# A row panel kept in the ring between two passes over an adjacency matrix, and a diagonal added by TensorE

## The edit

The row panel 7 that HOP1 loads last stays in the ring: its pull reads the slots of HOP1 and covers all eight squares, so no column pull takes row 7. The turned square (7,7) stays in its tile slot for HOP2. HOP2 runs row 4 first, with (7,7) between its squares, and row 4 sums in `pe_far`. Squares of HOP2 may use tile slots between the last turn of HOP1 and the next turn. The `+ z` is now made of four small matmuls with the identity per row panel, and VectorE's `raise_diagonal` is gone.

```diff
-ROW_ORDER = {HOP1: range(PANELS), HOP2: (0, 7, 1, 6, 2, 5, 3, 4), ...
+ROW_ORDER = {HOP1: range(PANELS), HOP2: (7, 4, 0, 5, 1, 6, 2, 3), ...
@@ columns
+    if stage == HOP2 and i == 4:
+        return list(range(i, PANELS))
@@
-HOP2_LIST = squares(HOP2)
+HOP2_LIST = squares(HOP2)[1:PANELS - 4] + squares(HOP2)[:1] + squares(HOP2)[PANELS - 4:]
+LAST_ROWS_AT = 1
-PULL_AFTER = {0: 7, 7: 7, 1: 6, 6: 7, 2: 6, 5: 7, 3: 6}
+PULL_AFTER = {7: 4, 4: 7, 0: 7, 5: 7, 1: 6, 6: 7, 2: 7}
-EARLY_SUMS = {0: 7, 1: 6}
+EARLY_SUMS = {7: 4, 1: 6}
@@ pulls, column_pulls
-    return [(PULL, i, c) for c in range(QUARTERS - 1, i // 2 - 1, -1)]
+    return [(PULL, i, c) for c in range(QUARTERS - 1, (i // 2 if i < PANELS - 1 else 0) - 1, -1)]
-    return [(COLUMN, c, r) for r in range(PANELS - 1, 2 * c + 1, -1)]
+    return [(COLUMN, c, r) for r in range(PANELS - 2, 2 * c + 1, -1)]
@@ loads_of
+SAME = (PANELS - 1, PANELS - 1)
-        return halves(PULL, i, c)
+        return halves(HOP1 if i == PANELS - 1 else PULL, i, c)
+    if item == (HOP2,) + SAME:
+        return []
@@ places
+        if square[0] == HOP2:
+            t = min(between, key=lambda t: between[t][0])
+            if between[t][0] < gone[s] and LOAD_LAST[square][0] < TURN_AT[next_turn[t]]:
+                loads[RING + t] += 1
+                slot[square], count[square], after[square] = RING + t, loads[RING + t], between[t][1]
+                between[t] = LOAD_LAST[square][0], square
+                held[next_turn[t]] = square
+                continue
@@ is_far
-    return is_fused(stage, i, k) or stage == CHEB3 and ...
+    return is_fused(stage, i, k) or stage == HOP2 and i == 4 or stage == CHEB3 and ...
@@ TensorE
+            def own_rows(i, bank):
+                for b in range(PB):
+                    pe.matmul(bank[side(i), b * P:(b + 1) * P], z[:, i * PB + b, :], ident[:, :], start=False, stop=False)
@@ pull_row
-                    if item == pulls(i)[-1]:
-                        pe.wait_ge(diagonal_raised, ROW_ORDER[HOP2].index(i) + 1)
+                        if m == 0 and item[2] == i // 2:
+                            own_rows(i, bank)
@@ order behind HOP2
             pull_column(column_pulls(2))
-            pull_column(column_pulls(1)[:-1])
+            hop2_rows(ROW_ORDER[HOP2][-1])
+            for j in late_pulls():
+                pull_row(j)
+            pull_column(column_pulls(1))
             pull_row(ROW_ORDER[HOP2][-1])
-            pull_column(column_pulls(1)[-1:])
+            pull_column(column_pulls(0)[:1])
             pulled_rows(6)
-            pull_column(column_pulls(0)[:1])
+            pull_column(column_pulls(0)[1:2])
             pulled_rows(5)
-            pull_column(column_pulls(0)[1:3])
+            pull_column(column_pulls(0)[2:3])
             pulled_rows(4)
-            pull_column(column_pulls(0)[3:5])
+            pull_column(column_pulls(0)[3:4])
             pulled_rows(3)
-            pull_column(column_pulls(0)[5:])
+            pull_column(column_pulls(0)[4:])
@@ VectorE
-            def raise_diagonal(i):
-                for half, load in enumerate(halves(PULL, i, i // 2)):
-                    ...
-                    ins = dve.tensor_tensor(own, own, ident[:, :].unsqueeze(1).to_broadcast([P, 2, P]), ALU.add)
-                ins.then_inc(diagonal_raised, 1)
```

More of the change, by code:

```diff
@@ L48 @@
 S_EVEN, S_ODD, S_C2 = range(3)
-ROW_ORDER = {HOP1: range(PANELS), HOP2: (0, 7, 1, 6, 2, 5, 3, 4), CHEB1: range(PANELS - 1, -1, -1),
+ROW_ORDER = {HOP1: range(PANELS), HOP2: (7, 4, 0, 5, 1, 6, 2, 3), CHEB1: range(PANELS - 1, -1, -1),
              CHEB2: range(PANELS), CHEB3: (1, 7, 0, 6, 5, 2, 4, 3)}
@@ L160, in sequence @@
             seq += pulls(i)
+    seq += column_pulls(2)
     for i in late_pulls():
         seq += pulls(i)
-    seq += column_pulls(2) + column_pulls(1)[:-1] + pulls(ROW_ORDER[HOP2][-1]) + column_pulls(1)[-1:]
+    seq += column_pulls(1) + pulls(ROW_ORDER[HOP2][-1])
     seq += column_pulls(0) + belows(6) + belows(5) + belows(4) + belows(3) + belows(2) + belows(1) + belows(0)
@@ L224, in load_times @@
 def load_times():
-    first, last, before = {}, {}, -1
+    first, last, turn_at, before = {}, {}, {}, -1
     for place, item in enumerate(SEQUENCE):
@@ L230, in load_times @@
         if item in TURN_NO:
-            at = before - 0.5
+            at = turn_at[item] = before - 0.5
         if item not in PULL_NO:
@@ L237, in load_times @@
                 last[square] = at, item
-    return first, last
-LOAD_FIRST, LOAD_LAST = load_times()
+    return first, last, turn_at
+LOAD_FIRST, LOAD_LAST, TURN_AT = load_times()
 LOAD_LIST = sorted(LOAD_FIRST, key=lambda s: LOAD_FIRST[s])
@@ L249, in places @@
 def places():
-    slot, count, after = {}, {}, {}
+    slot, count, after, held = {}, {}, {}, {}
     holder = [None] * SLOTS
@@ L255, in places @@
     gone = [-2] * RING + [None] * TILES
+    between, next_turn = {}, {}
     for square in TURN_LIST:
-        holder[RING + tile_slot(square)] = ("tile", square)
-        gone[RING + tile_slot(square)] = SEQUENCE.index(square)
+        t = tile_slot(square)
+        holder[RING + t] = ("tile", square)
+        gone[RING + t] = SEQUENCE.index(square)
+        if square[0] == HOP1:
+            between[t] = gone[RING + t], ("tile", square)
+        else:
+            next_turn.setdefault(t, square)
+    t = tile_slot((HOP1,) + SAME)
+    held[next_turn[t]] = (HOP2,) + SAME
+    del between[t]
     for square in LOAD_LIST:
@@ L266, in places @@
         gone[s] = LOAD_LAST[square][0]
-    return slot, count, after
-SLOT, LOADS, AFTER = places()
+    return slot, count, after, held
+SLOT, LOADS, AFTER, HELD = places()
 def turn_banks():
@@ L306, in is_far @@
 def is_far(stage, i, k):
-    return is_fused(stage, i, k) or stage == CHEB3 and ROW_ORDER[CHEB3].index(i) % 2 == 1
+    return is_fused(stage, i, k) or stage == HOP2 and i == 4 or stage == CHEB3 and ROW_ORDER[CHEB3].index(i) % 2 == 1
 def sum_order():
@@ L346, in bank_order @@
     for p, (_, i, k) in enumerate(HOP2_LIST):
-        if p == 0:
+        if p == LAST_ROWS_AT:
             rows.append(("hop1", PANELS - 1))
@@ L494, in build @@
         z_ready = sem("z_ready")
-        diagonal_raised = sem("diagonal_raised")
         pull_joined = sem("pull_joined")
@@ L575, in lying @@
                 return slot_of(SLOT[square])[:, m, :]
+            if stage == PULL and i == PANELS - 1:
+                stage = HOP1
             start = SLOT[PULL if stage == HOP2 else stage, i, k // 2, m // 2] * TILE + (2 * (m % 2) + k % 2) * PANEL
@@ L579, in tile_of @@
         def tile_of(square):
+            if square == (HOP2,) + SAME:
+                square = (HOP1,) + SAME
             return slot_of(RING + tile_slot(square) if square in TURN_NO else SLOT[square])
@@ L784, in await_tile @@
                 if square not in TURN_NO:
-                    have(square)
+                    for load in loads_of(square):
+                        have(load)
                 else:
@@ L859, in pull_column @@
                     _, c, r = item
-                    if r == PANELS - 1:
+                    if r == PANELS - 2:
                         pe.wait_ge(evacuated, PB * len(TURN_LIST))
@@ L868, in pull_column @@
                             ins = pe.matmul(bank_of(item)[side(k), :], z[:, r * PB + m, :], lying((COLUMN, r, k), m),
-                                            start=(r == PANELS - 1 and m == 0), stop=(r == 2 * c + 2 and m == PB - 1))
+                                            start=(r == PANELS - 2 and m == 0), stop=(r == 2 * c + 2 and m == PB - 1))
                     ins.then_inc(pulled, 1)
@@ L938, in _ @@
                     pull_row(j)
-            for j in late_pulls():
-                pull_row(j)
-            hop2_rows(ROW_ORDER[HOP2][-1])
             def pulled_rows(k):
@@ L1142, in evacuate @@
                     need(act, stored[tile_slot(square)], 16 * SAVES[before])
+                    if square in HELD:
+                        act.wait_ge(multiplied, MULT_NO[HELD[square]] + 1)
                 for b in range(PB):
@@ L1148, in evacuate @@
                                    accum_out=total if square[0] == HOP1 else None).then_inc(evacuated, 1)
-                    if b == 1 and n:
+                    if b == 1 and n and n != PANELS * PANELS:
                         save(n - 1)
@@ L1166, in take_halves @@
             def take_halves(stage, i):
-                half = sum_side(stage, i)
-                act.wait_ge(multiplied, LAST_OF[stage, i, False] + 1)
+                half, far = sum_side(stage, i), is_far(stage, i, i)
+                act.wait_ge(multiplied, LAST_OF[stage, i, far] + 1)
                 await_sums(act, stage, i)
                 other = flip_side(stage, i)
-                act.activation(half_of(stage, i), pe_near[:, :], ACT.Copy).then_inc(near_taken, 1)
-                act.wait_ge(near_taken, NEAR_NO[stage, i] + 1)
+                if far:
```

(20 more changed lines are left out.)

## The program it belongs to

```python
# layer 0, two hops
for k in range(2):
    agg = adj @ x
    x = tanh(concatenate([agg, x], axis=1) @ W[k])
# layer 1, GCN
deg = adj.sum(axis=0) + 1.0
z = rsqrt(deg)[:, None] * (x @ W)
out = relu(rsqrt(deg)[:, None] * (adj.T @ z + z) + b)
# layer 2, Chebyshev: three products with L = adj
terms = [x, L @ x]
for _ in range(2, 4):
    terms.append(2.0 * (L @ terms[-1]) - terms[-2])
# layer 3, attention over adj: per row its largest entries decide
```

## Where the time went without the edit

| what | value |
|---|---|
| median of 3 runs | 1038.04 us (1033.14 to 1038.56) |
| profiled execution | 1040.49 us, span 1038.7 us |
| TensorE busy | 915.3 us (88%) |
| VectorE busy | 474.3 us (46%) |
| ScalarE busy | 257.6 us (25%) |
| HBM read, written | 306.64 MB, 69.21 MB |

### One profiled run, no edit

The page is one execution under the profiler, slowest core; times in us unless marked ns, Lnnn a source line. Parts: engine busy times, 40 slices in busy tenths (PEclk is TensorE's granted clock), DMA queues, the critical chain, the costliest instruction groups (busy, mean ns, idle before and its releaser), DMA issues.

```text
span 1038.7 us, 11851 instructions
## 1 busy us (share of the span) xinstructions
PE 915.3 (88%) x4274; PEld 454.2 (44%) x4274; DVE 474.3 (46%) x1283; ACT 257.6 (25%) x701; POOL 73.9 (7%) x88
## 2 busy tenths in 40 slices
PE   5899999999999799988878899999999999999600
PEld 3566666666664433333223453444444444344300
DVE  6697666655641515253315663433114311255545
ACT  3476656556453312121000130100000000000000
POOL 4000000000000000000000001112102200000073
PEclk9899999999999999999999999999999999999855
DMA  9999999999999979999999998999988998997022
GB/s 294 398 414 419 420 419 421 421 425 421 422 425 419 360 291 414 418 415 417 409 409 413 420 410 345 421 422 409 352 322 328 370 357 318 359 422 282 17 37 45
DMA packets 83870, 376.68 MB, mean 363 GB/s; under 512 B 19360, under 2 KB 19424, under 8 KB 55904
## 3 DMA queue, kind: packets, MB, share of 16 engines
q1 hardware_dynamic: 70624, 298.86, 72.8%
q10 hardware_dynamic: 9216, 67.11, 15.4%
q0 software_dynamic: 3968, 9.90, 3.2%
HBM read 306.64 MB, written 69.21 MB: 362 GB/s over the span
## 4 chain that ended last, share of the span: by engine, by line
PE 72%; DMA 17%; DVE 4%; POOL 3%; issue 3%; SPq 1%; ACT 0%; POOLq 0%; DVEq 0%; ACTq 0%
PE pe_far L806 28%; PE pe_near L809 17%; DMA arena<-in_adj_dram 11%; PE pe_turn L779 10%; DMA arena<-turned_scratch 6%; PE pe_rows L892 4%; POOL vectors L752 3%; PE pe_more L779 3%; PE pe_far L809 2%; PE pe_turn L833 2%; PE pe_far L852 2%; PE pe_near L833 2%; PE pe_flip L885 1%; PE pe_more L852 1%; PE pe_rows L1063 1%
## 5 line engine op out<-in xcount | busy, mean ns | idle before, releaser
L806 PE MATMUL pe_far<-arena,vectors 128*128 128x512 f32 x672 | 295.7, 593 | 0.6 <-DVE vectors L1605 0.5
L809 PE MATMUL pe_near<-arena,vectors 128*64 128x512 f32 x880 | 210.3, 605 | 8.4 <-ACT half_sums L1172 5.0
L806 PEld LDWEIGHTS pe_far<-arena,vectors 128*128 128x128 f32 x672 | 124.4, 190 | 142.5 <-issue 141.4
L1345 DVE MAX8 top<-arena 128x8 f32<-128x512 f32 x256 | 158.3, 680 | 55.1 <-DMA arena<-in_adj_dram 53.6
L1147 ACT ACTIVATE arena<-pe_turn 128x512 f32<-128x512 f32 x240 | 137.3, 595 | 147.7 <-PE pe_turn L779 146.4
L779 PE MATMUL pe_turn<-ident,arena 128*128 128x128 f32 x960 | 127.0, 285 | 22.4 <-DMA arena<-in_adj_dram 12.2
L779 PEld LDWEIGHTS pe_turn<-ident,arena 128*128 128x128 f32 x960 | 111.8, 146 | 63.8 <-issue 48.5
L809 PEld LDWEIGHTS pe_near<-arena,vectors 128*64 128x64 f32 x880 | 55.6, 137 | 111.3 <-issue 82.0
L742 POOL DMA_INDIRECT pulled_sums<-in_adj_dram,cut_no_u x32 | 30.5, 952 | 795.9 <-DVE vectors L1337 606.1
L1592 DVE TENSOR_TENSOR sums<-pe_far,sums 64x512 f32<-64x512 f32 x14 | 9.6, 683 | 150.0 <-PE pe_far L806 150.0
L868 PE MATMUL pe_turn<-arena,vectors 128*64 128x512 f32 x192 | 43.8, 597 | 11.7 <-DMA arena<-in_adj_dram 11.7
(11 more groups left out here) (181 smaller groups left out, 676.5 us busy)
## 6 DMA issues: line engine op xcount, KB each, us to landing
arena<-turned_scratch SPq DMA_DIRECT2D x154, 1024.0 KB, 11.0
arena<-in_adj_dram SPq DMA_DIRECT2D x128, 1024.0 KB, 18.9
turned_scratch<-arena ACTq DMA_DIRECT2D x64, 1024.0 KB, 8.2
vectors<-in_x_dram SPq DMA_DIRECT2D x8, 128.0 KB, 13.0
feats_scratch<-below SPq DMA_DIRECT2D x8, 128.0 KB, 4.0
out_dram<-shared SPq DMA_DIRECT2D x4, 256.0 KB, 2.6
pulled_sums<-in_adj_dram,cut_no_u POOLq DMA_INDIRECT x32, 7.2
vectors<-feats_scratch,neighbour_u POOLq DMA_INDIRECT x32, 2.5
```

The costliest lines, as they stand in the source:

```text
L806: ins = pe.matmul(bank[:, :], vectors[:, k * PB + b, slot:slot + 2, :].rearrange("p a f -> p (a f)"), tile, start=(first and b == 0), stop ...
L809: ins = pe.matmul(bank[side(b), :], vectors[:, k * PB + b, slot, :], tile, start=(first and b < 2), stop=(last and b >= 2))
L1345: ins = dve.max(top8[:, m, :], lying(square, m))
```

## Measured

Run time went down by 1.1%.

| what | before | after |
|---|---|---|
| median | 1036.62 us (5 runs, 1033.14 to 1038.56) | 1025.11 us (5 runs, 1024.00 to 1026.52) |
| ratio | | 0.9894, 95% interval 0.9869 to 0.9919 |
| profiled execution, its span | 1040.49, 1038.7 us | 1024.00, 1022.2 us |
| HBM read | 306.64 MB | 297.21 MB |

The kernel became 11 us faster by the ratio (1.06% of 1036.6 us). The forecast was 1022 us, 1010 to 1034 us. The two profiled executions differ by 16.5 us, more than the medians do; the last experiment shows where.

A forecast was written before the change was run, and what follows sets the result against it. The prediction took transfers, more than TensorE, to bound the kernel between the hops and the column pulls' end: 22.5 us saved less about 8 for held slots, plus 2 for the hole, giving 1022 us, range 1010 to 1034 us.

The forecast's parts named there:

- Transfers bound the stretch: Between the hops and the end of the column pulls, transfers bind the kernel more than TensorE; DMA nearly always fully busy.
- 22.5 us for the bytes: Dropping panel 7's eight natural loads and square (7,7), 9.4 MB at 420 GB/s, saves about 22.5 us of DMA.
- Holding eight ring slots would cost 6 to 10 us of idle transfers: Until the first pull, eight early squares pass through two ring slots and freed tile slots: 6 to 10 us idle transfers.
- Three column steps go, and the last panel's pulls work with data that is there: In the pulls, three column steps of 5.12 us for 3.65 us of work go; panel 7's pulls move ahead.
- The diagonal: 8.7 us of waits against 4 us of small matmuls: In the pulls, 8.7 us of raised-diagonal waits go; 32 small matmuls of about 0.13 us each, 4 us, replace them.
- 2 us more from the stop of TensorE ahead of 361 us: Filling some of TensorE's 5.0 us hole before the turns at 361 us, with its slow clock, gives 2 us more.
- What is won before 640 us stays won: Behind 640 us TensorE is nearly full, so time won before it is kept to the end.
- The way to the slower side: Held slots starve TensorE before the first pull, clock falls, 22 us used up: 1042 us; chance of slower 0.07.

The follow-up runs named there:

- the last experiment: The kernel before, unchanged, traced a second time: 1035.28 us, span 1033.5 us.

## Afterwards

### Why the prediction was right, and where its sum was off

The forecast was 1022 us with a range of 1010 to 1034 us, and the kernel took 1025.11 us. The main cause is the one that it named: in the stretch from the end of the first hop (303 us) to the end of the column pulls the transfers set the pace, and the change loads 9.4 MB less. Shown by adding the same 9.4 MB back as loads that nobody uses, with order, slots and TensorE's work untouched: 20.2 us slower than the changed kernel (ratio to before 1.0089 against 0.9894). With only panel 7's squares loaded again, and the load ring no longer held for them, the kernel took 1032.44 us (ratio 0.9966): 7.5 of the 11 us went.

The sum was off by more than the time shows. It gave 16.5 us of gain (22.5 for the bytes, less 8 for the held slots, and 2 for a stop of TensorE), and 11 were measured. The time missed by only 3 us in part by luck: the median of before was 1038.04 us from three runs when the forecast was made, and is 1036.62 us from five.

- **Transfers bound the stretch.** Right. The kernel before moves 407 GB/s over 262 us of it, 106.6 MB, in its second trace; the kernel after 393 GB/s over 251.5 us, 98.8 MB. At 407 GB/s those would take 242.8 us: the bytes save 19.2 us and the lower rate gives 8.7 us back. The Trainium skill, in "DMA: Bandwidth & Descriptors", under the bandwidths measured from HBM to SBUF, has 425 GB/s for a 16 MB load. The windows of 20 us with a full share show 404 to 426 GB/s here, but for one of 386, loads and stores together, so the trace comes near it.
- **22.5 us for the bytes.** A little high: the 9.4 MB of unused loads cost 20.2 us, 2.14 us per MB. They made the stretch 20.7 us longer and its rate rose from 393 to 397 GB/s, so a part of them found transfer time that had been idle.
- **Holding eight ring slots would cost 6 to 10 us of idle transfers; the sum took 8.** Right in kind, small in size. The shares of 0.76 and 0.70 between 300 and 340 us are 11.6 us of unused transfer time, and the two runs with bytes put back give 17.9 - 7.5 = 10.4 us, by subtraction and not from a run of its own. It is a wait for the stores of the first hop's last turned squares (40.3 us of SyncE's waits), since loads that found no ring slot used the tile slots behind them. It never became a wait of TensorE: 19.31 and 19.34 of 20 us busy there.
- **Three column steps go, and the last panel's pulls work with data that is there.** Borne out: TensorE's waits for column loads fell from 9.8 us (8.1 us in the second trace) to 5.8 us.
- **The diagonal: 8.7 us of waits against 4 us of small matmuls, within the same slack.** The sum gave it no term of its own, and it deserved none. The waits went, but VectorE, which they were put down to, had itself waited for the loads (37.4 us idle ahead of its additions, 0.42 us each). In the kernel before, the identity matmuls alone made it 0.33% slower (0.11 to 0.54%); in the changed kernel, with VectorE raising the diagonals again and panel 7's early, it took 1021.92 us, no slower than with them. Their price was too low: the 32 matmuls are 64 instructions in the trace, where a transpose, by which they were priced, is one, and they cost 6.6 us of busy TensorE time.
- **2 us more from the stop of TensorE ahead of 361 us, with its low clock.** Not borne out as a term of the median. A second trace of the unchanged kernel (1035.28 us) has no such stop, and its column pulls end 6.9 us earlier. The forecast read one long execution, 1040.49 us, 2.5 us above the median known then, as the kernel's habit. The stop is not unique, though: with the identity matmuls alone in the kernel before, an execution of 1040.58 us shows one of 3.10 us. How often it comes, and whether the new order rules it out, is open; none of the five traces in the new order has it between 350 and 365 us.
- **What is won before 640 us stays won.** Right. Of 18.5 us between the two first traces at the end of the column pulls 16.5 us were left at the end, and of 11.6 us against the second trace of before 11.3 us. The first pair loses 1.7 us at one place where the clock fell in one trace alone: in the changed kernel's the granted clock is 0.66 from 915 to 920 us, after TensorE had idled 2.17 us, and 16 matmuls take 5.35 us; in the first trace of before they take 3.65 us, in the second 5.27 us.
- **The way to the slower side**, a starved TensorE and a low clock before the first pull, did not come, but it is near: when VectorE reached that pull 6.6 us late, the transfers' share fell to 0.56 behind it, the clock to 0.82, and the kernel lost 6.6 us against the form with the early raise.

The measured terms: -20.2 us for the bytes, +10.4 us for the held ring, together -9.8 of -11 us. The last 1 us is the new order, the second bank and the identity matmuls together; they were not taken apart.

### What to carry to other kernels

Where transfers bound a stretch, price a change by its bytes and by the transfer time that its slots leave unused: data kept for reuse saves its load, and blocks the ring until its last user is done, so that user belongs as early as it can be (6.6 us of delay cost 6.6 us here). A wait on an engine that touches a fresh load can be a wait for the load, as here; look at what that engine waited for before the touch is moved elsewhere. Compare the profiled execution's time with the median before a single hole is put into the sum, or trace the kernel twice.

### What the runs showed of the hardware

- TensorE's clock after a short idle time is not the same each time. After 4.96 us without work (1038.7 us span) it was granted 0.50 from 360 to 365 us, which is the level of 1.2 GHz, and 16 transposes took 3.65 instead of 2.08 us. All eight traces have 2.16 to 2.17 us without work ahead of the third product's rows; behind it 16 matmuls take 3.65 us in four of them and 5.27 to 6.17 us in the other four. Two of them:

```profile
915.30 1.07 PE L931 MATMUL pe_rows<-stack,sums 128*128 128x64 f32 x8 [2.17 <-issue]
916.30 5.35 PE L843 MATMUL pe_near<-arena,vectors 128*64 128x512 f32 x16
```

```profile
914.48 1.08 PE L927 MATMUL pe_rows<-stack,sums 128*128 128x64 f32 x8 [2.17 <-issue]
915.48 3.65 PE L844 MATMUL pe_near<-arena,vectors 128*64 128x512 f32 x16
```

The first is the changed kernel, the second the form with the diagonals raised early. The Trainium skill, in "TensorE: Matmul & The Clock Gate", under "What's actually happening", has an idle array at 1.2 GHz and a busy one at 2.4 GHz; the granted clocks of 0.50 and 1.00 in this case's windows are these two levels.
- One execution of the unchanged kernel held a 4.96 us stop of TensorE that its records give no releaser for, with the transfers' share at 0.53 from 360 to 380 us; another execution of the same kernel showed no stop there and a share of 0.88. With the identity matmuls alone in the same order the stop was 3.10 us and the share 0.69. What stopped it was not found.
